# A routed mixture of experts on one core: the down projection in fp32 products, and single tiles beside whole ones

**Trace summary.** One profiled execution on the slowest core, in us unless ns is written; L12 is line 12 of the kernel. 1 busy time (PEld: TensorE's weight loads), 2 busy tenths in 40 slices (PEclk: granted clock), 3 DMA queues, 4 the chain that ended last, 5 costly groups with the idle time before them and its releaser, 6 DMA issues.

```text
span 319.1 us, 7107 instructions
## 1 busy us (share of the span) xinstructions
PE 243.5 (76%) x2210; PEld 171.8 (54%) x2210; DVE 238.6 (75%) x653; ACT 214.8 (67%) x491; POOL 157.8 (49%) x155
## 2 busy tenths in 40 slices
PE   0764859759795498969687269999999999997920
PEld 0343446446464164645445158777777777774610
DVE  4799996799986689897996027888888888886810
ACT  2554798898875665635456188888888888874620
POOL 1000000027774007777887204777777777777660
PEclk9999796999999599998999559999999999999965
DMA  7999000002321002267122481545455546111292
GB/s 219 383 315 371 3 1 0 2 17 105 116 102 73 2 1 87 98 206 275 67 76 103 149 279 53 146 134 179 149 145 163 152 123 184 53 51 49 38 164 28
DMA packets 24037, 38.79 MB, mean 122 GB/s; under 512 B 3760, under 2 KB 15024, under 8 KB 23440
## 3 DMA queue, kind: packets, MB, share of 16 engines
q1 hardware_dynamic: 15264, 22.97, 23.6%
q0 software_dynamic: 8736, 15.34, 16.3%
HBM read 22.97 MB, written 19.66 MB: 134 GB/s over the span
## 4 chain that ended last, share of the span: by engine, by line
PE 47%; DVE 19%; ACT 11%; issue 7%; DMA 6%; POOL 5%; SPq 2%; DVEq 0%; ACTq 0%
PE bank L414 6%; PE bank L415 5%; PE bank L416 5%; PE bank L428 5%; DMA rows<-in_x 4%; PE bank L429 4%; POOL table L992 4%; PE bank L391 3%; PE bank L367 3%; ACT rows L536 3%; PE bank L369 3%; PE bank L368 3%; PE bank L430 3%; ACT n L522 3%; DVE stats L712 2%
## 5 line engine op out<-in xcount | busy, mean ns | idle before, releaser
L992 POOL DMA_INDIRECT table<-rows,place x64 | 68.7, 1073 | 100.8 <-DVE place L770 61.8
L1033 POOL DMA_INDIRECT out<-w_full x78 | 80.1, 1026 | 40.8 <-DVE w_full L957 22.2
L945 DVE SCALAR_TENSOR_TENSOR hid<-bank,h_scale,n1T 128x512 f32<-128x512 f32 x39 | 29.3, 750 | 19.1 <-PE bank L416 9.7
L414 PE MATMUL bank<-xT_hi,w_split 128*128 128x256 f16 x156 | 43.2, 277 | 0.0
L415 PE MATMUL bank<-xT_lo,w_split 128*128 128x256 f16 x156 | 43.1, 276 | 0.0
L416 PE MATMUL bank<-xT_hi,w_split 128*128 128x256 f16 x156 | 43.1, 276 | 0.0
L627 ACT ACTIVATE hid_hi<-hid 128x512 f16<-128x512 f32 x39 | 24.6, 630 | 15.7 <-DVE hid L945 14.2
L428 PE MATMUL bank<-w_split,hid_hi 128*128 x156 | 32.5, 223 | 2.9 <-ACT n1T L622 1.4
L582 ACT ACTIVATE n1T<-bank,g_scale 128x512 f32<-128x512 f32 x32 | 21.9, 687 | 16.6 <-PE bank L369 16.6
L382 PE MATMUL bank<-w_split,hid_hi 128*128 128x128 f16 x128 | 23.6, 226 | 12.4 <-DVE hid_lo L902 12.4
L536 ACT ACTIVATE rows<-rows,nb,r 128x128 f32<-128x128 f32 x64 | 25.5, 480 | 9.4 <-DVE nb L727 9.4
(11 more groups left out here) (127 smaller groups left out, 638.1 us busy)
## 6 DMA issues: line engine op xcount, KB each, us to landing
w_full<-table SPq DMA_DIRECT2D x39, 264.0 KB, 3.1
rows<-in_x SPq DMA_DIRECT2D x8, 512.0 KB, 6.9
w_full<-in_weights SPq DMA_DIRECT2D x3, 1152.0 KB, 10.1
table<-in_pads SPq DMA_DIRECT2D x1, 2112.0 KB, 10.2
table<-in_pads SPq DMA_DIRECT2D x8, 264.0 KB, 4.3
out<-rows POOLq DMA_DIRECT2D x6, 256.0 KB, 6.7
out<-w_full POOLq DMA_INDIRECT x78, 2.4
table<-rows,place POOLq DMA_INDIRECT x64, 2.5
```

The source lines that it names most:

```text
L414: mm(o, w_of(kind, e, 0, c), xT_hi[k][:], start=True, stop=False)
L945: v.scalar_tensor_tensor(out=hid[j % 2][:], in0=up_bank[j % 2][:], scalar=h_scale[:, 0:1], in1=silu[j % 2], op0=ALU.mult, op1=ALU.mult).th ...
L992: g.indirect_dma_start(table[:, :], bass.IndirectOffsetOnAxis(ap=place[:, i:i + 1], axis=0), rows[:, i, :], None).then_inc(done, 16)
L1033: g.indirect_dma_start(out[:, :], bass.IndirectOffsetOnAxis(ap=x_in[k][:, s, 2 * D:2 * D + 1].bitcast(I32), axis=0), x_in[k][:, s, 0:D], N ...
```

**Timings so far.**

| what | value |
|---|---|
| median of 3 runs | 324.1 us (319.9 to 367.46) |
| the profiled execution's own time | 320.9 us |
| its span | 319.1 us |
| mean granted TensorE clock | 0.926 of full speed |
| busy PE / DVE / ACT / POOL | 243.5 / 238.6 / 214.8 / 157.8 us |
| chain that ended last: PE / DVE / ACT / issue / DMA / POOL | 47 / 19 / 11 / 7 / 6 / 5% |

**Reference program.**

```python
# x: (16, 512, 128) fp32, 8192 tokens
x = x + attn(layernorm(x), A, B, C, D)       # h = a*h + B x along the sequence, y = C h + D x
n = layernorm(x)
shared = (silu(n @ sg.T) * (n @ su.T)) @ sd.T            # 128 -> 256 -> 128
logits = n @ gate_w.T                                    # 8 experts
top_id, score = argmax(logits), sigmoid(max(logits))
xs = n * score[:, None]
routed = sum_e [top_id == e] (silu(xs @ rg[e].T) * (xs @ ru[e].T)) @ rd[e].T
x = x + shared + routed
```

**Change tried.** The down projection, shared and routed, multiplies the fp32 hidden activation by the fp32 weights in one product each, in place of three of fp16 halves; the copies, subtractions and scales that served the halves go, and the tile pipeline is one step shorter. The down weights stay in their buffer, so four of the twelve ring buffers move to memory of their own. The 39 tiles become 32 whole ones of 256 rows and 7 single ones of 128 rows; the tile map takes 24 steps in place of 12. The third pair of inputs is loaded ahead of the second and third weights, and the small tables behind all inputs. One of the three maxima over weights goes, and one of the remaining two moves.

```diff
             load_x(1)
-            sp.dma_start(tri[:], tri_ones[:, 0:P]).then_inc(s_tri, 16)
-            sp.dma_start(ones[:], tri_ones[:, P:2 * P]).then_inc(s_tri, 16)
-            sp.dma_start(ids[:], token_ids).then_inc(s_ids, 16)
-            for k in range(3):
-                sp.dma_start(w_full[:, k, :], weights[k]).then_inc(s_w[k], 16)
-            for q in range(2, PAIRS):
-                load_x(q)
+            sp.dma_start(w_full[:, 0, :], weights[0]).then_inc(s_w[0], 16)
+            load_x(2)
+            for k in range(1, 3):
+                sp.dma_start(w_full[:, k, :], weights[k]).then_inc(s_w[k], 16)
+            sp.dma_start(ids[:], token_ids).then_inc(s_ids, 16)
+            for q in range(3, PAIRS):
+                load_x(q)
...
+    WHOLE = NT // SH
+    TILES = WHOLE + E - 1
+    def halves(j):
+        return SH if j < WHOLE else 1
+    def width(j):
+        return P * halves(j)
...
             def shared_down(b):
-                pe.wait_ge(s_hl, b * FC + FC)
+                pe.wait_ge(s_hid, b * FC + FC)
...
-                        mm(o, hi, w_split[:, 2, 0, 0, f], start=(c == 0), stop=False)
-                        mm(o, hi, w_split[:, 2, 0, 1, f], start=False, stop=False)
-                        last = mm(o, lo, w_split[:, 2, 0, 0, f], start=False, stop=(c == FC - 1))
+                        last = mm(o, hid[2 * par + c][:, tok], w_full[:, 2, f], start=(c == 0), stop=(c == FC - 1))
...
+            def down_of(j, c):
+                return w_line[:, bass.ds(expert(j) + 2 * EW * F + P * c, P)]
...
             def routed_down(j):
-                pe.wait_ge(r_hl, j + 1)
+                pe.wait_ge(r_hid, j + 1)
                 after(pe, r_out, j - 1)
-                for s in range(SH):
+                for s in range(halves(j)):
                     o = down_bank[j % 2][:, P * s:P * (s + 1)]
                     for c in range(FC):
-                        mm(o, hid_hi[k][:, slot], w_of(2, e, 0, c), start=(c == 0), stop=False)
-                        mm(o, hid_hi[k][:, slot], w_of(2, e, 1, c), start=False, stop=False)
-                        last = mm(o, hid_lo[k][:, slot], w_of(2, e, 0, c), start=False, stop=(c == FC - 1))
+                        slot = slice(width(j) * c + P * s, width(j) * c + P * (s + 1))
+                        last = mm(o, hid[j % 4][:, slot], down_of(j, c), start=(c == 0), stop=(c == FC - 1))
...
-                if 1 <= s < 4:
+                if 1 <= s < 3:
                     weights_hi(s - 1)
...
-            def routed_hi(j):
-                act.wait_ge(r_hid, j + 1)
-                after(act, r_o, j - HRING + 1)
-                run(hid_hi[j % HRING][:], hid[j % 2][:], ACT.Copy).then_inc(r_hh, 1)
...
                 if s == -1:
                     weight_max(0)
-                    weight_max(1)
-                if s == 0:
-                    weight_max(2)
...
-            for k in range(3):
+            for k in range(2):
                 shared_weights_lo(k)
...
-            def routed_lo(j):
-                k = j % HRING
-                dve.wait_ge(r_hh, j + 1)
-                after(dve, r_o, j - HRING + 1)
-                v.tensor_tensor(out=hid_lo[k][:], in0=hid[j % 2][:], in1=hid_hi[k][:], op=ALU.subtract).then_inc(r_hl, 1)
...
             def scatter_result(j):
                 k = j % XRING
                 pool.wait_ge(r_out, j + 1)
-                for s in range(SH):
+                for s in range(halves(j)):
                     g.indirect_dma_start(out[:, :],
```

More of the change, by code:

```diff
@@ L24 @@
 W_SCALE = 1024.0
-H_SCALE = 0.25
 XRING = 12
+IN_WEIGHTS = 8
 XTRING = 4
-HRING = 4
 ROUTE = 5
@@ L74, in block_kernel, with stored @@
     col, CW = const_layout(E, GT, TILES)
+    def halves(j):
+        return SH if j < WHOLE else 1
+    def width(j):
+        return P * halves(j)
+    def stored(k, j):
+        return 16 * sum(halves(i) for i in range(k, j, XRING))
     table = nc.dram_tensor("table", (E * REGION + E * SLOTS, ROW), F32, kind="Internal").ap()
-    table_tiles = table.rearrange("(n p s) r -> n p s r", p=P, s=SH)
     with ExitStack() as ctx:
@@ L103, in block_kernel @@
         warm = sb("warm", [P, 1])
-        ones_f = sb("ones_f", [4, P])
+        ones_f = sb("ones_f", [3, P])
         d_diag = sb("d_diag", [P, P])
[L106 to L110, removed]
+        w_max = sb("w_max", [P, 3])
+        w_two = sb("w_two", [3, 1])
+        w_diag = sb("w_diag", [3, 3])
+        w_mul = sb("w_mul", [P, 3])
         l_scale = sb("l_scale", [P, 1])
@@ L139, in block_kernel @@
         pad_place = sb("pad_place", [P, E], I32)
[L140 to L143, removed]
+        count_f = sb("count_f", [P, E])
+        halves_i = sb("halves_i", [P, E], I32)
+        halves_f = sb("halves_f", [P, E])
+        whole_i = sb("whole_i", [P, E], I32)
+        whole_f = sb("whole_f", [P, E])
+        end_whole = sb("end_whole", [P, E + 1])
+        whole = sb("whole", [P, E + 1])
+        single = sb("single", [P, E])
+        end_single = sb("end_single", [P, E])
+        whole_gain = sb("whole_gain", [P, E])
+        next_gain = sb("next_gain", [P, E])
+        single_gain = sb("single_gain", [P, E])
+        first_single = sb("first_single", [P, 1])
         ended = sb("ended", [P, TILES, E])
@@ L150, in block_kernel @@
         silu = [n1T[0][:], n1T[1][:]]
[L151 to L155, removed]
+        hid = [sb(f"hid{k}", [P, SEQ]) for k in range(4)]
+        x_rings = (w_line[:, 0:IN_WEIGHTS * SH * ROW].rearrange("p (k s r) -> p k s r", k=IN_WEIGHTS, s=SH),
+                   sb("x_ring", [P, XRING - IN_WEIGHTS, SH, ROW])[:])
+        x_in = [x_rings[k // IN_WEIGHTS][:, k % IN_WEIGHTS] for k in range(XRING)]
         xT_hi = [sb(f"xT_hi{k}", [P, SLOTS], F16) for k in range(XTRING)]
@@ L168, in block_kernel @@
         ones_e = const[:, col["ones_e"]]
+        round_up = const[:, col["round_up"]]
         tile_no = const[:, col["tile_no"]]
-        bank7, c7 = columns((("logits", GT * E), ("ranks", GT * E), ("two", 4)))
+        bank7, c7 = columns((("logits", GT * E), ("ranks", GT * E), ("two", 3)))
         kept, KEPT = columns((("numbers", E), ("segment", E * (GT + 1)), ("mean1", 2 * PT), ("mean2", 2 * PT),
-                              ("inverse", 4), ("top", 1)))
+                              ("inverse", 3), ("top", 1)))
         scratch = sb("scratch", [P, KEPT])
@@ L254, in load_tile @@
                 k = j % XRING
-                after(sp, s_stored[k], 16 * SH * (j // XRING))
+                n = halves(j)
+                after(sp, s_stored[k], stored(k, j))
                 nc.sync.reg_load(row_reg[j % 2], tile_rows[0:1, j:j + 1])
-                row = nc.sync.snap(row_reg[j % 2], min_val=0, max_val=E * REGION // SLOTS + E - 1)
-                sp.dma_start(x_in[k], table_tiles[bass.ds(row, 1)].rearrange("o p s r -> (o p) s r")).then_inc(s_xin[k], 16)
+                row = nc.sync.snap(row_reg[j % 2], min_val=0, max_val=E * (REGION + SLOTS) - P * n)
+                sp.dma_start(x_in[k][:, 0:n, :],
+                             table[bass.ds(row, P * n), :].rearrange("(p s) r -> p s r", s=n)).then_inc(s_xin[k], 16)
             def store_pads(e):
@@ L412, in routed_gate_up @@
                     for c in range(FC):
[L413 to L416, removed]
+                        o = banks[j % 2][:, w * c:w * (c + 1)]
+                        mm(o, w_of(kind, e, 0, c), xT_hi[k][:, 0:w], start=True, stop=False)
+                        mm(o, w_of(kind, e, 0, c), xT_lo[k][:, 0:w], start=False, stop=False)
+                        last = mm(o, w_of(kind, e, 1, c), xT_hi[k][:, 0:w], start=False, stop=True)
                     last.then_inc(done, 1)
             def routed_down(j):
-                pe.wait_ge(r_hl, j + 1)
+                pe.wait_ge(r_hid, j + 1)
                 after(pe, r_out, j - 1)
-                k = j % HRING
-                e = expert(j)
-                for s in range(SH):
+                for s in range(halves(j)):
                     o = down_bank[j % 2][:, P * s:P * (s + 1)]
                     for c in range(FC):
-                        slot = slice(SLOTS * c + P * s, SLOTS * c + P * (s + 1))
-                        mm(o, hid_hi[k][:, slot], w_of(2, e, 0, c), start=(c == 0), stop=False)
-                        mm(o, hid_hi[k][:, slot], w_of(2, e, 1, c), start=False, stop=False)
-                        last = mm(o, hid_lo[k][:, slot], w_of(2, e, 0, c), start=False, stop=(c == FC - 1))
+                        slot = slice(width(j) * c + P * s, width(j) * c + P * (s + 1))
+                        last = mm(o, hid[j % 4][:, slot], down_of(j, c), start=(c == 0), stop=(c == FC - 1))
                 last.then_inc(r_o, 1)
@@ L452, in _ @@
                     ranks(s // GROUP - 1)
-            pe.wait_ge(s_wlo, 3)
+            pe.wait_ge(s_wlo, 2)
+            pe.wait_ge(s_w[2], 16)
             pe.wait_ge(s_n1T, PAIRS * 2)
@@ L594, in late_base @@
```

(135 more changed lines are left out.)

104 lines of the change are left out of this document (43 added, 61 removed).

**Effect.** New time over old: 0.9427, so faster.

The changed kernel takes 303.54 us (median of 10 runs, 301.88 to 304.6) against 321.91 us; the ratio is 0.9427, with a 95% interval of 0.939 to 0.9464. One of the ten runs of the kernel before was slow (367.46 us), and the ratio is of the fast runs alone. The profiled execution took 305.83 us, 2.3 us above the median, with a span of 303.6 us.

What follows compares the result with a forecast made beforehand. GpSimd's result scatters, at TensorE's pace, were taken to bound the routed stage, and its table scatters the path before. From 320.9 us, 9 (front), 2 (table), 9 (single tiles) and 2 (earlier start, end) left about 299 us, range 291 to 309.

Steps and rivals of the forecast that it cites:

- GpSimd limits the routed stage, and the single tiles pay by their scatters: Routed stage: GpSimd issues two result scatters per whole tile; 71 scatters instead of 78, at 1.33 us, save 9 us.
- a whole tile's scatters keep their pace of 1.33 us: Routed stage: GpSimd stays at two scatters for a whole tile, one every 1.33 us, 2.66 us a tile.
- TensorE gains 0.4 us a tile: Routed down projection: four fp32 products cost about 0.5 us, so the tile drops by 0.4 us on TensorE.
- the front, everything ahead of the first early table scatter, gains 9 us: Front: 7 us from new load order and one maximum fewer, 2 us from weight work taken off ScalarE and VectorE.
- near 18: First residual: runs near 18 us instead of 24.65 with the new order and one maximum fewer, a gain of 7 us.
- The 2 us put down for weight work on top: Front: 2 us more for the weight work taken off ScalarE and VectorE.
- the longer tile map hides behind the table scatters: Table stage: the longer tile map hides behind GpSimd's table scatters, from 118.89 to 176.54 us.
- an earlier start: Table stage: scatters stay 40 in number; faster shared blocks give only about 2 us, by starting them earlier.
- the routed results start 1 us earlier behind the table, and the end gains 1 us: Routed stage: shorter hidden chain starts scatters perhaps 1 us earlier; late blocks finish a little sooner, 1 us more.
- TensorE might fall to its lower clock in the routed stage and make the kernel slower: Routed stage: with lower clock a whole tile takes about 4 us, the kernel some 345 us; slower overall given 0.03.

**Why the prediction was right, and where its steps missed.**

**The main cause.** The kernel is 18.4 us faster chiefly because the stage of the routed result scatters shrank by 13.4 us in the traces, from 102.5 to 89.1 us. GpSimd issues two scatters for a whole tile and one for a single tile. Before, the 78 scatters came every 1.33 us, level with TensorE, which needed 2.66 us a tile. With fp32 down products TensorE's tile takes 2.42 us and GpSimd's scatters come every 1.27 us, with no idle time beyond 0.31 us between two. With the single tiles taken out of the changed kernel, the 78 scatters took 97.9 us: 4.6 us of the 13.4 come with the fp32 products, and 8.8 us with seven scatters fewer. The kernel then took 309.57 us, 6.0 us more than 303.54.

**That GpSimd limits the routed stage, and the single tiles pay by their scatters: right for the changed kernel.** The 8.8 us measured for seven scatters fewer match the predicted 9. But the prediction gave the fp32 products no part in the scatters' gain. With the single tiles put alone into the kernel before, it gained only 1.9 us (ratio 0.9942, 0.9919 to 0.9964): the stage shrank by 5.0 us and GpSimd waited for results. Two engines were level at 2.66 us a tile; relieving one shows little until the other is relieved too. In the changed kernel they are level once more: TensorE's routed down products start over 88.5 us, the scatters over 89.1.

**That a whole tile's scatters keep their pace of 1.33 us: mis-sized.** They came down to 1.273 us. In the kernel before, 36 of the 78 scatters took longer than 1 us, and all 36 started inside a VectorE subtraction of the hidden halves, which the change removes. Put back into the changed kernel as an unread operation, this subtraction lengthened the stage from 89.1 to 92.4 us, and a scatter that started inside it took 1.40 us instead of 0.97. The Trainium skill, page "SBUF — State Buffer", section "Who interferes with whom", states that a VectorE instruction with two SBUF inputs contends with a GpSimd instruction that reads SBUF. The trace agrees for this subtraction, whose two inputs lie in SBUF; the other VectorE operations of the stage have one input in PSUM, and with them alone no result scatter took longer than 0.973 us. The longer scatters of the kernel before add up to 4.6 us, all that the stage lost beside the single tiles. But it needed TensorE's shorter tile as well: TensorE's routed down products alone started over 101.0 us before (193.2 to 294.2), so without the hold and with TensorE as it was the stage of 102.5 us could have lost about 1.5 us (an estimate). No run took the hold out of the kernel before by itself.

**That TensorE gains 0.4 us a tile: mis-sized, it gained 0.24.** The prediction read sixteen records of fp32 products as sixteen products at 0.12 us. Each fp32 product leaves two records, so it costs about 0.22 us, and four of them take 0.89 us, no less than the twelve fp16 products (0.87 us). In a shared block eight of them take about 1.8 us, where 24 fp16 products took about 1.34, so there TensorE lost about 0.45 us a block. The 0.24 us is not in the products themselves, whose stretch has the same length; it lies between them: the gate and up products now pass to the down products without a gap (205.62, the last start, to 205.73 us), where before the last gate or up product started at 205.65 and the first down product at 206.00 us. Since GpSimd never waits for a result in the changed kernel, the miss cost the forecast nothing.

**That the front, everything ahead of the first early table scatter, gains 9 us: the step that failed; it gained 3.9 us up to the fifth scan, and 1.2 us at its end.** The third pair of inputs no longer holds up the first residual, but the residual ran at 21.04 us, not near 18, against 24.65 us before. What replaced the transfer was the kernel's own work: the first norm, the transposes and the first recurrence products (2.67 us of them on the chain) run until 15 us, and a maximum over a weight still takes 2.45 us just ahead of the residual. Of the three maxima, the change took away one that was not on this chain: there is one just ahead of the residual at 22.20 us before and at 18.59 us after. Without it the residual could have run at about 18.6 us (an estimate from this chain: TensorE's part was done at 18.3 us). The 2 us put down for weight work on top were 0.3: the later scan at 66.33 us before is at 62.40 us after, a lead of 3.93.

In the profiled execution only 1.2 us of these 3.93 reached the first early table scatter. About 1.1 us went near 74 us, where TensorE was granted 0.85 and 0.81 of its clock (70 to 75 and 75 to 80 us) and 1.00 in the kernel before: the sixth residual, at 79.65 us before and 76.80 after, has a lead of 2.85 us. About 1.0 us went in the first shared block. In both kernels TensorE waited 7.24 us for VectorE and was then granted 0.50 of its clock from 105 to 110 us; but the block's first twelve products took 5.10 us after, all of them at the lower clock, and 4.08 us before, where the clock rose behind the seventh. The last 0.5 us are the block's down products, slower in fp32. With unread products that kept TensorE busy through the wait it was granted 1.00, and the twelve products took 2.60 us. The Trainium skill, page "TensorE: Matmul & The Clock Gate", section "What's actually happening", says that the clock of this engine is gated by how busy it has been; the trace agrees, with 1.2 GHz after the wait and 2.4 GHz with the unread products. Part of the loss belongs to this one execution: two other variants with the same front, one without single tiles and one with the subtraction put back, had the first scatter at 116.7 and 115.9 us, against 118.7.

**That the longer tile map hides behind the table scatters: wrong, it cost 1.3 us.** It occupies VectorE from about 136.3 to 143.2 us, the sum of the next block comes after it, and GpSimd waits 1.60 us, where 0.30 us is usual. With the short map and no single tiles the table stage took 53.0 us instead of 54.7. That the stage gained 2.0 us all the same, as much as was predicted, is luck: the prediction expected it of an earlier start, which does not shorten the stage. In the kernel before, three scatters of 2.17, 2.61 and 2.62 us lay over the three large subtractions for the low halves of the weights, and the change takes one subtraction away; after it two such scatters are left, of 2.81 and 2.80 us, 0.8 us less together. Ten more, longer by 1.8 us together, each started inside a subtraction of the shared hidden halves, which the change removes; and a wait of 0.88 us at 125.6 us is gone.

**That the routed results start 1 us earlier behind the table, and the end gains 1 us: neither came.** The first result came 19.6 us after the last table scatter, against 18.3, and the tail took 21.5 us, against 21.7.

**That TensorE might fall to its lower clock in the routed stage and make the kernel slower: it did not.** From 200 to 260 us the granted clock was 1.00, with TensorE busy throughout.

So the forecast of 299 us lies 4.5 us below the 303.5 measured, inside its range. In the traces the span fell by 15.5 us where the prediction added up 22: the front gave 7.8 us less than predicted, the first result came 2.3 us later and the tail gave 0.8 us less, against a routed stage that gave 4.4 us more; the median lies 2.3 us below the profiled execution. The direction and the limit of the routed stage by GpSimd were right. That the total came this close is in part luck, as a gain that the prediction did not see, the faster scatters, made up for more than half of what it missed in the front.

**What to carry to other kernels.**

Where two engines keep the same pace in a stage, test both reliefs together: here seven scatters fewer were worth 1.9 us alone and 6.0 us once the fp32 products had freed TensorE and VectorE. Then look which engine is next: here the two are level again. Before a duration is read off a timeline, count the program's products against the records of the group. A transfer that ends a wait is worth only the time until the work behind it is ready in any case, so look for the next thing on the chain before booking the gain.

**What the runs showed of the hardware.**

An indirect scatter of 128 rows from GpSimd takes 0.97 us with 0.30 us of issue: in the changed kernel's routed stage all 71 took 0.964 to 0.973 us, with TensorE busy throughout from 200 to 260 us. A VectorE subtraction of two SBUF operands holds a scatter that starts inside it: 0.43 us more where a subtraction of 0.68 us had 0.55 us left, and 1.84 us more (2.81 us in all) where one of 2.34 us had 1.97 us left. Four fp32 products of 128x128 by 128 columns take 0.89 us in the routed stage, as long as the twelve fp16 products of halves that they replace; in the shared blocks eight take about 1.8 us, against 1.34 us for 24 fp16 products. What they spare is the copy and the subtraction on two other engines.
